# Score vectors of a graph-attention head: loaded as one row and spread over the partitions by GpSimd, in a one-core graph layer

## The chip, the core and the metric

One core of one Trainium2 chip runs the whole layer. The metric is the device time in microseconds; three runs of the kernel before gave 181.89, 181.91 and 182.68 us, median 181.91. Its engines are TensorE (matmul), VectorE, ScalarE, GpSimd and SyncE, which here only issues DMAs; each has its own instruction stream, and they wait for each other through semaphores. The profile shortens them to PE, DVE, ACT, POOL and SP; PEld is TensorE's loading of the stationary operand, and a q behind a name (SPq) is an engine's issue queue.

## The reference, cut to what matters

x is 128 nodes by 768; there are 4096 edges (src, dst) among the 128 nodes. With xn the layer norm of x, the layer adds to x two things computed from xn, and then a small feed-forward net.

```
# graph attention, first layer: 8 heads of 768, W1 is 768 x 6144
h       = (xn @ W1).reshape(128, 8, 768)
alpha_s = einsum('nhc,hc->nh', h, a_src)      # one score vector of 768 a head
alpha_d = einsum('nhc,hc->nh', h, a_dst)      # and a second one
e       = leaky_relu(alpha_s[src] + alpha_d[dst]);  softmax over the edges into each dst
out     = elu(sum over edges of softmax * h[src] + b1)
# second layer: the same with one head, W2 is 6144 x 768, no elu
# beside it: linear attention of 12 heads of 64, relu features of 256, from xn @ qkv_w.T,
#            then @ proj_w.T + proj_b
# at the end: x + gelu(layernorm(x) @ w_in.T + b_in) @ w_out
```

So nine times (eight heads and the second layer) a 128x768 result is multiplied with two vectors of 768 and summed along the row. These are the score vectors that the change is about.

## The kernel before, in words

All data are fp32. The weights are 120 blocks of 128x768, called steps. A group of six steps makes one 128x768 product: `ORDER` is h0 q k h1 v h2 h3 h4 h5 l0 h6 l1 h7 l2 l3 l4 l5 l6 l7 out, where h is a head of the first layer, l a part of the second layer's product, q, k, v and out the linear attention's. Each block is loaded by SyncE (L286) into one of 12 buffers `raw`, in the order of the steps.

A step is done in one of two ways. Nine steps (`WHOLE`) are one fp32 pass. The other 111 are split: ScalarE copies the block rounded to fp32r into `w_hi` (L352), VectorE subtracts to get the rest `w_lo` (L542), and TensorE does three passes of the cheaper kind, hi x hi, hi x lo, lo x hi (L765). Each pass is two products of 128x384. There are seven buffers of `w_hi` and of `w_lo`. `xT_hi` and `xT_lo` are the same two parts of the turned input, used by h, q, k and v; `ao_hi` and `ao_lo` those of the turned attention output, used by out alone.

Each engine's order is written out: a loop over the 120 steps puts every other piece of work at a fixed step. In ScalarE's stream the split of step i+6 comes at the end of round i, in VectorE's that of step i+5; so VectorE can be at most that far ahead of TensorE. ScalarE's `take` (L375) copies a head's product to `h`. VectorE's `scores` (L570) then makes two products of `h` with `vecs`, each with a sum along the row; the first gives `source_ready`, the second `alpha_ready`. The rest of a head's chain (row, add_scores, maximum, exponent, normalise, turn, aggregate, elu) is spread over the rounds behind by `HEAD_AT` and `BESIDE_AT`. For q and k ScalarE copies the product to `qk` (L451), and TensorE turns it (L682) two steps later. At step 82 TensorE turns the attention output, and ScalarE and VectorE make `ao_hi` (L467) and `ao_lo` (L658) of it.

SyncE's stream is a loop over the loads u. From u = 12 on it waits until the buffer's old block has been used (`lo_done` for a split step). The score vectors are one more load in this stream (L301 to L306): one DMA broadcasts the two vectors of a head to all 128 partitions of `vecs`. There is one buffer: from the second on the issue waits for `alpha_ready` of the head before. The first stands behind load 16 (`FIRST_VECS_AFTER`), those of the other heads behind load FIRST[g] + 13, that of the second layer behind load 105.

GpSimd does a few small things at the start, `rstd` of the input's layer norm (L333), the clearing of `w_cent` (L342) when k has been turned, and `rstd` of the last layer norm near the end; between the last two it is idle.

Of the kernel before, what the change touches and what calls it, by code (L numbers as in the profile page):

```python
# [9 lines left out]
F32R = mybir.dt.float32r  # L10
# [3 lines left out]
P = 128  # L14
D = 768
HEADS = 8
# [27 lines left out]
FIRST = [sum(n for _, _, n in GROUPS[:g]) for g in range(len(GROUPS))]  # L44
# [50 lines left out]
PIECES = ((0, 1), (1, 3), (3, TB))  # L95
COUNT_AT, COUNTED_AT, SCALED_AT = 4, 10, 17
L2_VECS_AFTER = 105
ROWS_AFTER, SMALLS_AFTER, VECS_AFTER, FIRST_VECS_AFTER = 6, 18, 13, 16
ROW_SPLIT_AT, LOW_ROWS_AT = 2, 4


# [5 lines left out]
def build_gps_layer(nc, x, src, dst, w1, w2, qkv, proj, vectors, b1, rows, pm, w_in, b_in, w_out, out):  # L107
    ctx = ExitStack()
    with ctx:
        def sb(name, shape, dt=F32):  # L110
            return ctx.enter_context(nc.sbuf_tensor(name, shape, dt))
# [4 lines left out]
        def sem(name):  # L116
            return ctx.enter_context(nc.semaphore(name))
# [8 lines left out]
        xT_hi = sb("xT_hi", [P, TB, P], F32R)  # L126
        xT_lo = sb("xT_lo", [P, TB, P], F32R)
        x_sb = sb("x_sb", [P, D])
        h = sb("h", [P, 2, D])
        ao_hi = sb("ao_hi", [P, D], F32R)  # L130
        ao_lo = sb("ao_lo", [P, D], F32R)
        vecs = sb("vecs", [P, 2, D])
        yt = sb("yt", [P, D])
        et = sb("et", [P, D])
        hf = sb("hf", [P, D])
# [2 lines left out]
        dump = sb("dump", [P, D])  # L138
# [77 lines left out]
        count_psum, count_ready = sem("count_psum"), sem("count_ready")  # L216
        step_done, hi_done, lo_done = sem("step_done"), sem("hi_done"), sem("lo_done")
        h_ready = sem("h_ready")
        vecs_landed, alpha_ready = sem("vecs_landed"), sem("alpha_ready")
        source_ready, row_psum, score_ready = sem("source_ready"), sem("row_psum"), sem("score_ready")  # L220
        top_ready, expo_ready, att_ready = sem("top_ready"), sem("expo_ready"), sem("att_ready")
        rden_ready, relu_ready = sem("rden_ready"), sem("relu_ready")
# [19 lines left out]
        def weight_view(u):  # L242

            g, j = STEPS[u * STEPS_PER_LOAD]
            kind, n, _ = GROUPS[g]
            table, col = {"head": (w1, n * D), "q": (qkv, 0), "k": (qkv, D), "v": (qkv, 2 * D),
                          "layer2": (w2, 0), "out": (proj, 0)}[kind]
            if kind == "layer2":
                j += n * TB
            return table[j * P:(j + STEPS_PER_LOAD) * P, col:col + D].rearrange("(t p) c -> p t c", p=P)  # L250

        def raw_of(s):
            u = s // STEPS_PER_LOAD
            return raw[:, u % RAW, s % STEPS_PER_LOAD, :]
# [12 lines left out]
        @block_.sync  # L267
        def _(sp):
            sp.dma_start(x_sb[:, 0:HALF], x[:, 0:HALF]).then_inc(x_landed, 16)
            sp.dma_start(ends[:, 0, :], src).then_inc(edges_landed, 16)  # L270
            row_arrays = [(row_sb[0:ROWS, :], rows), (row_sb[LOW:LOW + ROWS, :], rows)]
            smalls = [(pm_sb[0:MD, :], pm), (pm_sb[MD:P, :], pm), (b1_sb[:, :, :], b1)]
            ffn_arrays = [(b_in_sb[k:k + HID, :], b_in) for k in (0, HALF_ROWS)]
            ffn_arrays += [(w_out_sb[a * HALF_ROWS:a * HALF_ROWS + HID, :], w_out[:, a * HALF:(a + 1) * HALF]) for a in range(2)]
            for u in range(LOADS):
                if u >= RAW:

                    old = [s for s in range((u - RAW) * STEPS_PER_LOAD, (u - RAW + 1) * STEPS_PER_LOAD)]
                    split = [s for s in old if SPLIT[s]]
                    whole = [s for s in old if not SPLIT[s]]  # L280
                    if split:
                        sp.wait_ge(lo_done, SPLITS_BY[split[-1]])
                    if whole:
                        sp.wait_ge(step_done, whole[-1] + 1)
                if u >= SINGLE_LOADS:
                    sp.dma_start(raw[:, u % RAW, :, :], weight_view(u)).then_inc(raw_landed[u % RAW], 16)  # L286
                else:
                    for s in range(u * STEPS_PER_LOAD, (u + 1) * STEPS_PER_LOAD):
                        sp.dma_start(raw_of(s), weight_view(u)[:, s % STEPS_PER_LOAD, :]).then_inc(first_landed[s], 16)
                if u == ROWS_AFTER:  # L290
                    sp.wait_ge(rows_clear, 1)
                    for tile, where in row_arrays:
                        sp.dma_start(tile, where).then_inc(rows_landed, 16)
                if u == FFN_LOADS_AT:
                    sp.wait_ge(ffn_clear, 2)
                    for tile, where in ffn_arrays:
                        sp.dma_start(tile, where).then_inc(ffn_landed, 16)
                if u == SMALLS_AFTER:
                    for tile, where in smalls:
                        sp.dma_start(tile, where).then_inc(small_landed, 16)  # L300
                for c, g in CHAINS:  # L301
                    if u == (FIRST_VECS_AFTER if c == 0 else FIRST[g] + VECS_AFTER if c < HEADS else L2_VECS_AFTER):
                        if c:
                            sp.wait_ge(alpha_ready, c)
                        sp.dma_start(vecs[:, :, :], vectors[c:c + 1].partition_broadcast(P)
                                     ).then_inc(vecs_landed, 16)  # L306
            sp.wait_ge(high_half_ready, 1)
            sp.dma_start(out[:, HALF:D], yt[:, HALF:D]).then_inc(stored, 16)
            sp.wait_ge(stored, 32)


        @block_.gpsimd
        def _(pool):
            def pick_row(r):
                nc.gpsimd.tensor_scalar(pick[:, r, :], ones[:, :], ident[:, r:r + 1], ident[:, LOW + r:LOW + r + 1],
                                        ALU.mult, ALU.add).then_inc(pick_ready, 1)

            nc.gpsimd.memset(minus_half[:, :], -0.5).then_inc(const_ready, 1)
            nc.gpsimd.memset(eps[:, :], FEATURE_EPS).then_inc(const_ready, 1)
            nc.gpsimd.memset(minus_one[:, :], -1.0).then_inc(const_ready, 1)  # L320
            nc.gpsimd.memset(ones[:, :], 1.0).then_inc(const_ready, 1)
            pool.wait_ge(const_ready, 4)

            nc.gpsimd.affine_select(out=ident[:, :], in_=ones[:, :], compare_op=ALU.is_equal, fill=0.0,
                                    base=0, pattern=[[-1, P]], channel_multiplier=1).then_inc(ident_ready, 1)
            nc.gpsimd.iota(column[:, :, :], [[1, P], [0, HOT_PAIR]], base=0, channel_multiplier=0,
                           allow_small_or_imprecise_dtypes=True).then_inc(column_ready, 1)
            pool.wait_ge(ident_ready, 1)
            for r in range(2):
                pick_row(r)  # L330
            for n in range(2):
                pool.wait_ge(var_ready, n + 1)
                nc.gpsimd.tensor_tensor(rstd[:, :], vpe[:, :], minus_half[:, :], ALU.pow).then_inc(rstd_ready, 1)  # L333
                if n == 0:
                    for r in range(2, 4):
                        pick_row(r)
                    pool.wait_ge(pick_ready, 4)

                    nc.gpsimd.tensor_scalar(pick[:, 3, :], pick[:, 3, :].bitcast(F32), ident[:, ROWS - 1:ROWS],
                                            ident[:, LOW + ROWS - 1:LOW + ROWS], ALU.add, ALU.add).then_inc(pick_ready, 1)  # L340
                    pool.wait_ge(qkT_psum, 2)
                    nc.gpsimd.memset(w_cent[:, :, :], 0.0).then_inc(clear_parts, 1)  # L342


        @block_.scalar
# [143 lines left out]
        def _(dve):  # L489
# [80 lines left out]
            def scores(c):  # L570

                def dot(a):
                    return nc.vector.tensor_tensor_reduce(out=dump[:, :], in0=h[:, c % 2, :], in1=vecs[:, a, :],  # L573
                                                          scale=1.0, scalar=0.0, op0=ALU.mult, op1=ALU.add,
                                                          accum_out=alpha[:, a:a + 1])
                dve.wait_ge(h_ready, c + 1)
                dve.wait_ge(vecs_landed, 16 * (c + 1))
                if c:
                    dve.wait_ge(score_ready, c)
                    dve.wait_ge(row_psum, c)  # L580
                dot(0).then_inc(source_ready, 1)
                dve.wait_ge(source_ready, c + 1)
                dot(1).then_inc(alpha_ready, 1)
# [48 lines left out]
            for i in range(len(STEPS)):  # L632
# [15 lines left out]
                if i == CENTRE_AT:  # L648

                    dve.wait_ge(clear_parts, 1)  # L650
                    for k in (0, HALF_ROWS):
                        nc.vector.scalar_tensor_tensor(out=w_cent[:, :, k:k + HID],
                                                       in0=w_total[:, :].unsqueeze(1).broadcast_to([P, TB, HID]),
# [291 lines left out]
```

## Time and profile before

| | |
|---|---|
| median of three runs | 181.91 us (181.89 to 182.68) |
| the profiled execution | 181.65 us, span 179.9 us |
| TensorE busy | 173.9 us, 97% |
| VectorE busy | 159.3 us, 89% |
| ScalarE busy | 143.2 us, 80% |
| GpSimd busy | 6.9 us, 4% |
| DMA | 55.75 MB, mean 310 GB/s |
| clock granted to TensorE | full in all 40 slices |

The span is the time from the first to the last event of the profiled execution; its device time is 1.75 us longer. Busy shares add up an engine's instructions; matmuls are pipelined, and their ends are modelled. GpSimd's spans are rough. A window row gives, for a stretch of time, how long each engine was busy in it. Where the chain of waits names an engine and a line, the end of the kernel hung on that instruction; where it names a DMA, on that transfer.

### The profile page before, as it was taken

The page shows a single profiled execution, that of the slowest core. Times are in us where ns is not written, and L with a number is a line of the kernel's source. Part 1 is how long each engine was busy: PE and PEld are TensorE (multiplying, and loading weights), DVE is VectorE, ACT ScalarE, POOL GpSimd, SP SyncE. Part 2 cuts the span into 40 slices and gives each one's busy share as a digit, 9 for nine tenths or more (in the row PEclk, how much of TensorE's full clock was granted, in tenths as well). Part 3 has the DMA queues.
Part 4 walks back from the last instruction along what each step waited for, and adds up shares of the span by engine and source line. Part 5 has one row for each costly group of instructions (what it writes and reads, how often), then busy time and mean ns, then how long its engine had stood idle before and what let it go on. Part 6 is the DMA issues. An engine that isn't in the chain of part 4 may idle for free.

```text
span 179.9 us, 3056 instructions
## 1 busy us (share of the span) xinstructions
PE 173.9 (97%) x1055; PEld 160.5 (89%) x1055; DVE 159.3 (89%) x266; ACT 143.2 (80%) x252; POOL 6.9 (4%) x18
## 2 busy tenths in 40 slices
PE   7999999899999999999999999999999999999992
PEld 7769999798989987989989799999999999999760
DVE  3899996998999989999996999999999899999361
ACT  3149958987999986798988989987999999784631
POOL 7500000100000000000000000000000000000010
PEclk9999999999999999999999999999999999999999
DMA  5999999999999999989997399999999999920002
GB/s 148 326 400 402 405 368 385 402 408 397 402 406 404 342 342 380 359 297 287 409 399 308 78 347 384 318 261 390 342 284 292 342 391 409 396 97 0 0 0 87
DMA packets 20178, 55.75 MB, mean 310 GB/s; under 512 B 2778, under 2 KB 3642, under 8 KB 20164
## 3 DMA queue, kind: packets, MB, share of 16 engines
q1 hardware_dynamic: 19588, 55.02, 83.4%
q10 hardware_dynamic: 576, 0.56, 1.0%
q8 instruction: 8, 0.13, 0.3%
q14 instruction: 6, 0.05, 0.1%
HBM read 55.17 MB, written 0.39 MB: 309 GB/s over the span
## 4 chain that ended last, share of the span: by engine, by line
PE 78%; DMA 11%; DVE 3%; SPq 3%; ACT 2%; issue 1%; ACTq 0%
PE acc L765 59%; DMA raw<-in_w_dram 7%; PE wk L805 6%; DMA raw<-in_qkv_dram 4%; PE wk L815 4%; PE small L829 3%; SPq L286 2%; PE small L838 1%; DVE w_lo L542 1%; ACT w_hi L352 1%; PE wk L682 1%; PE small L891 1%; PE plane L797 1%; DVE hf L666 1%; PE plane L793 1%
## 5 line engine op out<-in xcount | busy, mean ns | idle before, releaser
L542 DVE TENSOR_TENSOR w_lo<-raw,w_hi 128x768 fp32r<-128x768 f32 x111 | 100.7, 951 | 4.8 <-ACT w_hi L352 4.6
L352 ACT CAST w_hi<-raw 128x768 fp32r<-128x768 f32 x111 | 90.7, 850 | 8.8 <-DMA raw<-in_qkv_dram 3.2
L765 PE MATMUL acc<-w_hi,xT_hi 128*128 128x384 f32 x114 | 32.0, 362 | 0.0
L765 PE MATMUL acc<-w_hi,xT_lo 128*128 128x384 f32 x114 | 29.2, 336 | 0.0
L765 PE MATMUL acc<-w_lo,xT_hi 128*128 128x384 f32 x114 | 29.1, 336 | 0.0
L765 PE MATMUL acc<-w_hi,hid_hi 128*128 128x384 f32 x96 | 25.7, 348 | 0.0
L765 PE MATMUL acc<-w_hi,hid_lo 128*128 128x384 f32 x96 | 24.4, 335 | 0.0
L765 PE MATMUL acc<-w_lo,hid_hi 128*128 128x384 f32 x96 | 24.4, 335 | 0.0
L765 PEld LDWEIGHTS acc<-w_hi,xT_hi 128*128 128x128 f32 x114 | 19.4, 189 | 2.3 <-issue 0.7
L765 PEld LDWEIGHTS acc<-w_hi,xT_lo 128*128 128x128 f32 x114 | 20.6, 188 | 0.0
L765 PEld LDWEIGHTS acc<-w_lo,xT_hi 128*128 128x128 f32 x114 | 20.6, 188 | 0.0
L573 DVE CUSTOM_DVE_ANT_0 dump<-h,vecs 128x768 f32<-128x768 f32 x18 | 17.2, 957 | 2.0 <-ACT h L375 1.2
L765 PEld LDWEIGHTS acc<-w_hi,hid_lo 128*128 128x128 f32 x96 | 17.3, 188 | 0.0
L765 PEld LDWEIGHTS acc<-w_lo,hid_hi 128*128 128x128 f32 x96 | 17.3, 188 | 0.0
L765 PEld LDWEIGHTS acc<-w_hi,hid_hi 128*128 128x128 f32 x96 | 16.5, 189 | 0.8 <-issue 0.7
L406 ACT ACTIVATE yt<-wk,b_sb 128x128 f32<-128x128 f32 x48 | 13.3, 386 | 0.4 <-PE wk L805 0.4
L765 PE MATMUL acc<-raw,xT 128*128 128x384 f32 x36 | 12.8, 493 | 0.1
L805 PE MATMUL wk<-attT,h 128*128 128x128 f32 x96 | 12.0, 275 | 0.0
L805 PEld LDWEIGHTS wk<-attT,h 128*128 128x128 f32 x96 | 11.8, 191 | 0.0
L765 PEld LDWEIGHTS acc<-raw,xT 128*128 128x128 f32 x36 | 6.4, 190 | 3.9 <-ACT xT L363 0.4
L375 ACT COPY h<-acc 128x768 f32<-128x768 f32 x9 | 7.2, 802 | 1.2 <-PE acc L765 1.2
L414 ACT ACTIVATE et<-yt,columns 128x768 f32<-128x768 f32 x8 | 7.9, 990 | 0.0
(122 smaller groups left out, 187.3 us busy)
## 6 DMA issues: line engine op xcount, KB each, us to landing
raw<-in_w_dram SPq DMA_DIRECT2D x96, 384.0 KB, 6.3
raw<-in_qkv_dram SPq DMA_DIRECT2D x18, 384.0 KB, 9.9
vecs<-in_vectors_dram SPq DMA_DIRECT2D x9, 768.0 KB, 6.4
raw<-in_proj_dram SPq DMA_DIRECT2D x6, 384.0 KB, 5.1
x_sb<-in_x_dram SPq DMA_DIRECT2D x1, 192.0 KB, 2.9
x_sb<-in_x_dram ACTq DMA_DIRECT2D x1, 192.0 KB, 3.2
out_dram<-yt ACTq DMA_DIRECT2D x1, 192.0 KB, 2.1
out_dram<-yt SPq DMA_DIRECT2D x1, 192.0 KB, 2.3
```

Source lines behind the costliest of these rows:

```text
L286: sp.dma_start(raw[:, u % RAW, :, :], weight_view(u)).then_inc(raw_landed[u % RAW], 16)
L352: nc.scalar.copy(w_hi[:, n % PARTS, :], raw_of(s)).then_inc(hi_done, 1)
L375: nc.scalar.copy(halves(h[:, c % 2, :]), blocks(acc[BANK[g]])).then_inc(h_ready, 1)
L406: last = nc.scalar.activation(yt[:, t * P:(t + 1) * P], block(wk, t), ACT.Identity, bias=b1_sb[:, c, t:t + 1], scale=1.0)
L414: nc.scalar.activation(et[:, :], yt[:, :], ACT.Exp, bias=minus_one[:, 0:1], scale=1.0).then_inc(elu_exp_ready, 1)
L542: nc.vector.tensor_tensor(w_lo[:, n % PARTS, :], raw_of(s), w_hi[:, n % PARTS, :].bitcast(F32), ALU.subtract).then_inc(lo_done, 1)
L573: return nc.vector.tensor_tensor_reduce(out=dump[:, :], in0=h[:, c % 2, :], in1=vecs[:, a, :], scale=1.0, scalar=0.0, op0=ALU.mult, op1=AL ...
L666: nc.vector.tensor_tensor(hf[:, c0:c1], acc[BANK[G_OUT]][:, a, 0:c1 - c0], x_sb[:, c0:c1], ALU.add).then_inc(res_ready, 1)
L765: last = nc.tensor.matmul(bank[:, a, 0:c1 - c0], left, right[:, c0:c1], start=opens and k == 0, stop=closes and k == len(passes) - 1)
L805: last = nc.tensor.matmul(block(wk, t), h[:, c % 2, cols], attT[:, :], start=True, stop=True)
L815: last = nc.tensor.matmul(wk[:, h, m * MF:(m + 1) * MF], pm_sb[rows_, m * P:(m + 1) * P], qkT[rows_, t, :, :].rearrange("p a n -> p (a n)" ...
L829: last = nc.tensor.matmul(small[:, h * P:(h + 1) * P], feats[:, h, k_at:k_at + P], feats[:, h, q_at:q_at + P], start=(m == 0), stop=(m == 1))
```

## The change

SyncE loads the two vectors of a head as one row of 1536 floats into one partition of a new tile `vec_rows`. Four partitions of it are used in turn (0, 32, 64, 96), each with a semaphore of its own. The rows of heads 0 to 3 stand behind loads 8 to 11; the others stand where the broadcasts stood, and wait for `vecs_ready` of four rows before instead of `alpha_ready` of the head before. GpSimd then spreads the row over all partitions of `vecs` with `partition_broadcast`, when the row has landed and both scores of the head before are made. The first is issued ahead of the clearing of `w_cent`, the other eight behind it. VectorE waits for `vecs_ready` in place of the DMA. `ao_hi` and `ao_lo` are no tiles any more, but views of `xT_hi` and `xT_lo`.

```diff
--- before.py
+++ after.py
@@ -95,7 +95,8 @@
 PIECES = ((0, 1), (1, 3), (3, TB))
 COUNT_AT, COUNTED_AT, SCALED_AT = 4, 10, 17
 L2_VECS_AFTER = 105
-ROWS_AFTER, SMALLS_AFTER, VECS_AFTER, FIRST_VECS_AFTER = 6, 18, 13, 16
+ROWS_AFTER, SMALLS_AFTER, VECS_AFTER, FIRST_VECS_AFTER = 6, 18, 13, 8
+VEC_ROWS, VEC_STRIDE = 4, 32
 ROW_SPLIT_AT, LOW_ROWS_AT = 2, 4
 
 
@@ -126,10 +127,11 @@
         xT_hi = sb("xT_hi", [P, TB, P], F32R)
         xT_lo = sb("xT_lo", [P, TB, P], F32R)
         x_sb = sb("x_sb", [P, D])
+        ao_hi = xT_hi[:, :, :].rearrange("p t n -> p (t n)")
+        ao_lo = xT_lo[:, :, :].rearrange("p t n -> p (t n)")
         h = sb("h", [P, 2, D])
-        ao_hi = sb("ao_hi", [P, D], F32R)
-        ao_lo = sb("ao_lo", [P, D], F32R)
-        vecs = sb("vecs", [P, 2, D])
+        vecs = sb("vecs", [P, 2 * D])
+        vec_rows = sb("vec_rows", [P, 2 * D])
         yt = sb("yt", [P, D])
         et = sb("et", [P, D])
         hf = sb("hf", [P, D])
@@ -216,7 +218,7 @@
         count_psum, count_ready = sem("count_psum"), sem("count_ready")
         step_done, hi_done, lo_done = sem("step_done"), sem("hi_done"), sem("lo_done")
         h_ready = sem("h_ready")
-        vecs_landed, alpha_ready = sem("vecs_landed"), sem("alpha_ready")
+        vec_row_landed, vecs_ready, alpha_ready = [sem(f"vec_row_landed{i}") for i in range(VEC_ROWS)], sem("vecs_ready"), sem("alpha_ready")
         source_ready, row_psum, score_ready = sem("source_ready"), sem("row_psum"), sem("score_ready")
         top_ready, expo_ready, att_ready = sem("top_ready"), sem("expo_ready"), sem("att_ready")
         rden_ready, relu_ready = sem("rden_ready"), sem("relu_ready")
@@ -299,11 +301,12 @@
                     for tile, where in smalls:
                         sp.dma_start(tile, where).then_inc(small_landed, 16)
                 for c, g in CHAINS:
-                    if u == (FIRST_VECS_AFTER if c == 0 else FIRST[g] + VECS_AFTER if c < HEADS else L2_VECS_AFTER):
-                        if c:
-                            sp.wait_ge(alpha_ready, c)
-                        sp.dma_start(vecs[:, :, :], vectors[c:c + 1].partition_broadcast(P)
-                                     ).then_inc(vecs_landed, 16)
+                    if u == (FIRST_VECS_AFTER + c if c < VEC_ROWS else FIRST[g] + VECS_AFTER if c < HEADS else L2_VECS_AFTER):
+                        if c >= VEC_ROWS:
+                            sp.wait_ge(vecs_ready, c - VEC_ROWS + 1)
+                        at = VEC_STRIDE * (c % VEC_ROWS)
+                        sp.dma_start(vec_rows[at:at + 1, :], vectors[c:c + 1].rearrange("c a d -> c (a d)")
+                                     ).then_inc(vec_row_landed[c % VEC_ROWS], 16)
             sp.wait_ge(high_half_ready, 1)
             sp.dma_start(out[:, HALF:D], yt[:, HALF:D]).then_inc(stored, 16)
             sp.wait_ge(stored, 32)
@@ -325,6 +328,13 @@
                                     base=0, pattern=[[-1, P]], channel_multiplier=1).then_inc(ident_ready, 1)
             nc.gpsimd.iota(column[:, :, :], [[1, P], [0, HOT_PAIR]], base=0, channel_multiplier=0,
                            allow_small_or_imprecise_dtypes=True).then_inc(column_ready, 1)
+            def spread_vecs(c):
+                pool.wait_ge(vec_row_landed[c % VEC_ROWS], 16 * (c // VEC_ROWS + 1))
+                if c:
+                    pool.wait_ge(alpha_ready, c)
+                at = VEC_STRIDE * (c % VEC_ROWS)
+                nc.gpsimd.partition_broadcast(vecs[:, :], vec_rows[at:at + 1, :]).then_inc(vecs_ready, 1)
+
             pool.wait_ge(ident_ready, 1)
             for r in range(2):
                 pick_row(r)
@@ -338,8 +348,11 @@
 
                     nc.gpsimd.tensor_scalar(pick[:, 3, :], pick[:, 3, :].bitcast(F32), ident[:, ROWS - 1:ROWS],
                                             ident[:, LOW + ROWS - 1:LOW + ROWS], ALU.add, ALU.add).then_inc(pick_ready, 1)
+                    spread_vecs(0)
                     pool.wait_ge(qkT_psum, 2)
                     nc.gpsimd.memset(w_cent[:, :, :], 0.0).then_inc(clear_parts, 1)
+                    for c in range(1, HEADS + 1):
+                        spread_vecs(c)
 
 
         @block_.scalar
@@ -570,11 +583,11 @@
             def scores(c):
 
                 def dot(a):
-                    return nc.vector.tensor_tensor_reduce(out=dump[:, :], in0=h[:, c % 2, :], in1=vecs[:, a, :],
+                    return nc.vector.tensor_tensor_reduce(out=dump[:, :], in0=h[:, c % 2, :], in1=vecs[:, a * D:(a + 1) * D],
                                                           scale=1.0, scalar=0.0, op0=ALU.mult, op1=ALU.add,
                                                           accum_out=alpha[:, a:a + 1])
                 dve.wait_ge(h_ready, c + 1)
-                dve.wait_ge(vecs_landed, 16 * (c + 1))
+                dve.wait_ge(vecs_ready, c + 1)
                 if c:
                     dve.wait_ge(score_ready, c)
                     dve.wait_ge(row_psum, c)
```

## Rows read from the trace of the kernel before

**Rows 1.** The page: busy us (share of the span) and instructions of an engine.

```profile
PE 173.9 (97%) x1055; PEld 160.5 (89%) x1055; DVE 159.3 (89%) x266; ACT 143.2 (80%) x252; POOL 6.9 (4%) x18
```

**Rows 2.** Windows: stretch, busy PE, PEld, DVE, ACT, POOL, clock, DMA share, GB/s.

```profile
34.20:170.00 135.80, 135.80 (x837) 128.01 (x838) 127.94 (x213) 118.38 (x215) 0.74 (x1) 1.00 0.87 319
15.00:35.00 20.00, 19.32 (x132) 18.96 (x130) 17.61 (x25) 16.90 (x24) 0.00 (x0) 1.00 1.04 392
35.00:50.00 15.00, 15.00 (x90) 14.36 (x89) 13.95 (x26) 12.97 (x26) 0.74 (x1) 1.00 1.03 402
50.00:153.00 103.00, 103.00 (x649) 97.05 (x648) 98.64 (x165) 93.60 (x173) 0.00 (x0) 1.00 0.94 338
```

**Rows 3.** Waits: who waited for whom, us in total, times, longest.

```profile
PE wk L682 <- ACT qk L451: 0.7, 1, 0.7
...
SPq L305 <- DVE alpha L573: 17.9, 4, 5.2
```

**Rows 4.** The chain of waits in order of time: start, us, what.

```profile
20.81 11.75 DMA raw<-in_w_dram
...
33.31 0.80 ACT qk L451
...
34.16 0.88 PE wk L682 x6
...
139.67 23.93 PE acc L765 x138
```

**Rows 5.** The page: DMA issues, KB each, median us to landing.

```profile
vecs<-in_vectors_dram SPq DMA_DIRECT2D x9, 768.0 KB, 6.4
```

**Rows 6.** Timeline of SyncE's issues: start, us, what, count.

```profile
6.60 8.19 SPq L286 DMA_DIRECT2D raw<-in_qkv_dram  x10
14.83 0.43 SPq L305 DMA_DIRECT2D vecs<-in_vectors_dram  x1
```

**Rows 7.** Timeline of ScalarE: start, us, instruction, idle before and its releaser.

```profile
14.65 0.83 ACT L352 CAST w_hi<-raw 128x768 fp32r<-128x768 f32 x1 [0.38 <-DMA raw<-in_qkv_dram]
...
29.73 3.68 ACT L352 CAST w_hi<-raw 128x768 fp32r<-128x768 f32 x4
```

**Rows 8.** Timeline of GpSimd, at the start and the clearing of w_cent.

```profile
1.43 1.51 POOL L326 IOTA column<- 128x256 bf16 x1
...
5.92 0.45 POOL L315 TENSOR_SCALAR pick<-ones,ident 128x128 fp32r<-128x128 f32 x1
...
7.03 0.83 POOL L339 TENSOR_SCALAR pick<-pick,ident 128x128 fp32r<-128x128 f32 x1
...
35.10 0.74 POOL L342 MEMSET qk<- 128x768 f32 x1 [27.25 <-PE wk L682]
```

**Rows 9.** Timeline of VectorE: start, us, instruction, count.

```profile
5.97 0.49 DVE L525 TENSOR_SCALAR hf<-x_sb,mv,rstd 128x128 f32<-128x128 f32 x1 [0.67 <-POOL rstd L333]
...
18.95 0.96 DVE L542 TENSOR_TENSOR w_lo<-raw,w_hi 128x768 fp32r<-128x768 f32 x1
...
60.32 0.08 DVE L573 DVE_READ_ACCUMULATOR2_ANT alpha<- 128x1 f32 x1
...
66.94 0.96 DVE L573 CUSTOM_DVE_ANT_0 dump<-h,vecs 128x768 f32<-128x768 f32 x1 [0.39 <-ACT h L375]
...
151.83 12.24 DVE L542 TENSOR_TENSOR w_lo<-raw,w_hi 128x768 fp32r<-128x768 f32 x14
```

**Rows 10.** Groups of VectorE by shape: busy us, mean ns, idle before.

```profile
L525 DVE TENSOR_SCALAR hf<-x_sb,mv,rstd 128x384 f32<-128x384 f32 x1 | 0.5, 465 | 0.0
...
L525 DVE TENSOR_SCALAR hf<-x_sb,mv,rstd 128x256 f32<-128x256 f32 x1 | 0.4, 399 | 0.0
```

**Rows 11.** Single lines of VectorE: count, duration ns min/median/max, first and last start.

```profile
L509 DVE TENSOR_TENSOR scratch<-column,endf x8: 677/679/745, 7.3 to 13.3; 128x1024 bf16<-128x1024 bf16 x8
...
L573 DVE CUSTOM_DVE_ANT_0 dump<-h,vecs x18: 951/958/960, 34.5 to 165.5; 128x768 f32<-128x768 f32 x18
```

**Rows 12.** Timeline of TensorE at the fifth split step.

```profile
20.50 0.51 PE L765 MATMUL acc<-w_hi,xT_hi 128*128 128x384 f32 x2
```

## The prediction

> **What bounds the kernel now.** I read the busy shares first: TensorE is busy 173.9 us of a span of 179.9, VectorE 159.3 [rows 1]. Then the windows: from 34.2 to 170 TensorE is busy 135.80 of 135.80 us, at full granted clock; from 15 to 35 it is busy 19.32 of 20, so 0.68 us are missing there [rows 2]. The waits name them: TensorE waited 0.7 us, once, for ScalarE's copy of `qk` (L451) before turning k (L682) [rows 3]. The chain of waits says why that copy was late: a weight load issued at 20.81 lands 11.75 us later, ScalarE splits that weight, and only then, at 33.31, comes the copy, which stands behind it in its fixed order [rows 4]. The load took that long because the queue was full: the DMA share is 1.04 in 15:35 and 1.03 in 35:50, against 0.94 from 50 on [rows 2]. SyncE waited 17.9 us, in four waits, at the issue of `vecs` [rows 3], with weight loads behind it; but TensorE never idles after 34.2, so those waits cost nothing at the end.
>
> The bound is therefore TensorE's own work, and what a faster supply can give back is that one hole. What can hurt is VectorE: it makes each `w_lo`, at most five steps ahead, and is busy 98.64 of 103 us between 50 and 153 [rows 2].
>
> **The traffic removed.** Nine broadcasts of 768 KB [rows 5] become nine rows of 6 KB, 7.0 MB less. The first is issued at 14.83 [rows 6], ahead of the loads of steps 17 and later, the one that lands at 32.55 among them. At the 392 GB/s of 15:35 [rows 2] its 786,432 bytes take 2.0 us. So that load lands near 30.5, and its split and the copy of `qk` come up to 2 us sooner, where 0.7 is enough. TensorE doesn't wait for it before it turns k (at 34.16 now [rows 4]): 0.68 us less. What is late next? Nothing that I find: its next holes are in the tail, after 170, which this change leaves alone. The eight later broadcasts gone make the loads behind them earlier, which only deepens a lead. Gain: 0.68 us, once.
>
> **The issues added and moved on SyncE.** Four row loads now stand behind weight loads 8 to 11, the first eight steps earlier than before. Ten weight issues take 8.19 us from 6.60 on, and a `vecs` issue takes 0.43 [rows 6], so four more are 1.7 us of issue time. They meet a queue that is behind: at 14.65 ScalarE still waits for the weight of step 7 [rows 7], which was issued near 6.6. Cost 0; if the queue had run dry it would be up to 1.7 us. SyncE's later row loads wait for a broadcast of three heads ago instead of for the scores just made; what is queued behind them is weight loads, and they gain. Row 0 lands with load 8, near 15.7 (one load of 1.0 us behind step 7's).
>
> **The broadcasts on GpSimd.** No row here shows this operation. Its result is 128x1536. A memset of 128x768 takes 0.74 us, twice that is 1.5. A `tensor_scalar` of 128 columns takes 0.45, 5.4 us by its rate, and iota 1.51 for 256 columns, 9.1 us [rows 8]. I take 1.5, since its output too needs no arithmetic, and keep up to 9.1. On GpSimd, the first one stands ahead of the clearing of `w_cent`, which nobody needs before step 100; the last ends long before the `rstd` of the tail. A broadcast may start when both scores of the head before are made, and has to be done at the next head's first score. The tightest room is from 60.40 to 66.94, 6.5 us [rows 9]. Cost of the new wait 0, as long as a broadcast takes less than that.
>
> **VectorE while GpSimd reads.** This is the uncertain term. VectorE's splits and scores read two tensors of SBUF each. Overlaps in the trace are few. `hf` 128x128 started at 5.97 [rows 9], 0.05 us behind a GpSimd `tensor_scalar` [rows 8], and took 0.49 us, where 128x256 took 399 ns and 128x384 465 [rows 10]; by their slope 128 columns are 0.33, so it lost 0.15 us. The first of eight `scratch` began at 7.3 inside GpSimd's `pick` (7.03, 0.83 us) [rows 8]; the longest of the eight is 745 ns against a median of 679: 0.07 us lost at most. The clearing of `w_cent`, 0.74 us from 35.10 on, lay over the first two score products, and all eighteen are between 951 and 960 ns: nothing lost [rows 8, 11]. Bounds for one broadcast: nothing, to its whole length. I take 0.15 us, the larger loss measured, 1.4 us over nine.
>
> Is that covered? VectorE is idle 2.39 us in 15:35, 1.05 in 35:50 and 4.36 in 50:153 [rows 2]. Its lead is thinnest at two places. At the start, the fifth split is made by 19.91 [rows 9] and TensorE takes it at 20.50 [rows 12]: 0.6 us. At the end, 138 products take 23.93 us from 139.67 on [rows 4], 1.04 a step, so step 105 begins at 154.2; VectorE starts its `w_lo` at 151.83 (the 14 of that row and one at the end are the last fifteen) [rows 9] and has it by 152.8: 1.4 us. All that it may lose before 153 is 7.8 + 1.4 = 9.2 us, 1.02 for each of nine broadcasts, and over the first one 0.6. Both are far above 0.15. Cost 0.
>
> **`ao_hi` and `ao_lo` in `xT_hi` and `xT_lo`.** The last head's steps (72 to 77) are over when the attention output is turned, at step 82. The same instructions and waits: 0.
>
> **The sum.** The profiled execution is 181.65 us, 179.9 of it span. 181.65 - 0.68 + 0 = 180.97. The median of the runs is 181.91, 0.26 above it; the same edit there gives 181.2 us.
>
> **Rival one: GpSimd holds VectorE for the length of each broadcast (slower).** Then nine lengths b stand against the 9.2 us of cover, and above b = 1.02 us VectorE sets the end: 181.9 + 9 b - 9.2. With b = 1.5 that is 186.2, with 2.1 it is 191.6, with 5.4 it is 221. For it: the losses measured have its sign, the short operations may have held VectorE only while their 128 columns were read, VectorE is 96% busy in 50:153, and each row that bounds b from above gives more than 1.02. Against it: a GpSimd operation of 0.83 us cost VectorE 0.07. The Trainium skill (SBUF — State Buffer, section "SBUF: two separate sides") has this as a rule: VectorE with two SBUF inputs and a GpSimd operation that reads SBUF take a shared port pair by an exclusive lock, for the whole instruction, and the loser is fully blocked. By that rule the time would be this rival's, 186.2 or more. The trace does not decide it: a full block of `scratch` until `pick` was done would have cost it 0.56 us, not 0.07.
>
> **Rival two: the spread vectors come late.** At iota's rate a broadcast is 9.1 us, 2.6 more than the tightest room. No more than four heads follow each other that closely, so VectorE would wait 10.4 us at most. Against it stand 4.4 + 1.4 us of cover from 50 on and 2.0 of lead won at the start; 2.6 are left at most, and half of it gives 182.5. For it is that no row prices the operation; against it that only the slowest GpSimd row leads here.
>
> **Rival three: it doesn't do what it says.** The splits ahead of the copy of `qk` are held by something else than the load, such as the seven buffers of `w_hi`, and the hole stays: 181.9. For it: ScalarE runs four splits in 3.68 us from 29.73 on with no wait named [rows 7]. Against it, the chain names the load.
>
> **How the numbers follow.** The forecast 0.42; rival one 0.34; rival two 0.06; rival three 0.10; a partial hold of 0.3 to 1.0 us a broadcast, costing 0 to 0.4 us at the start, 0.08. A measurement of this kernel tells 0.5% (0.91 us) from no change. The forecast's gain is 0.37%; of its 0.42 I give 0.08 to over 0.5%, 0.34 to within. Same: 0.34 + 0.10 + 0.06 (of the partial hold) + 0.02 (of rival two) = 0.52. Slower: 0.34 + 0.02 + 0.04 = 0.40. Faster: 0.08. The forecast's own range is 180.7 to 182.0; the whole one reaches into rival one up to b = 2.1 and leaves out its longer broadcasts and a larger gain: 180.7 to 192.
>
> **What would show it.** Right: TensorE busy all of 15:35; `w_lo` still near 951 ns and evenly spaced; each broadcast under 6.5 us; SyncE without waits at the row loads. Wrong: `w_lo` longer, or with gaps between, while GpSimd is busy, and TensorE waiting for it (rival one); VectorE idle before the scores, released by GpSimd (rival two); 0.7 us still before the turning of k (rival three). What would make the forecast wrong is one number above all, the time that VectorE loses in a broadcast: over 1.02 us and the sign turns.

## The result and the profile after

The changed kernel takes 187.35 us in the median of four runs (187.08 to 188.17), the kernel before 182.3 us in the runs beside it: a ratio of 1.030, 95% interval 1.027 to 1.033. The prediction said 181.2 us, a small gain that can't be told from none. The time lies in its range of 180.7 to 192 us only because that range was stretched into rival one; it went the other way, 5 us slower. The profiled execution took 187.24 us, 185.5 of it span.

The page of the changed kernel: its busy shares, and two groups of instructions (busy us and mean ns in front of the second bar). They answer to [rows 1].

```profile
PE 175.8 (95%) x1055; PEld 160.3 (86%) x1055; DVE 170.4 (92%) x266; ACT 143.2 (77%) x252; POOL 27.3 (15%) x27
...
L555 DVE TENSOR_TENSOR w_lo<-raw,w_hi 128x768 fp32r<-128x768 f32 x111 | 108.1, 1022 | 1.5 <-ACT w_hi L365 1.5
...
L336 POOL PARTITION_BROADCAST vecs<-vec_rows x9 | 20.4, 2268 | 104.9 <-DMA vec_rows<-in_vectors_dram 68.0
```

VectorE does the same 266 instructions and is busy 170.4 us instead of 159.3. A `w_lo` (L542 before, L555 now) takes 1022 ns in the mean instead of 951. The nine broadcasts are new: 2.27 us each. The windows of the changed kernel, with the columns of [rows 2]:

```profile
15.00:35.00 20.00, 19.36 (x134) 18.84 (x131) 18.98 (x27) 17.71 (x24) 2.17 (x1) 1.00 1.04 390
35.00:50.00 15.00, 15.00 (x91) 14.35 (x89) 14.93 (x23) 12.32 (x25) 5.34 (x3) 1.00 0.98 367
50.00:153.00 103.00, 99.50 (x623) 92.28 (x622) 101.44 (x158) 89.29 (x168) 13.62 (x6) 1.00 0.78 260
```

TensorE had no idle time between 50 and 153; now it has 3.5 us there, though the DMA share has fallen from 0.94 to 0.78. Where the time goes is in the timelines of the changed kernel: three broadcasts and what VectorE did beside them (start, us, instruction).

```profile
61.45 1.80 POOL L336 PARTITION_BROADCAST vecs<-vec_rows  x1 [14.01 <-DVE alpha L586]
70.52 2.37 POOL L336 PARTITION_BROADCAST vecs<-vec_rows  x1 [7.27 <-DVE alpha L586]
81.68 2.37 POOL L336 PARTITION_BROADCAST vecs<-vec_rows  x1 [8.80 <-DVE alpha L586]
...
61.61 3.18 DVE L555 TENSOR_TENSOR w_lo<-raw,w_hi 128x768 fp32r<-128x768 f32 x2
...
70.27 0.95 DVE L555 TENSOR_TENSOR w_lo<-raw,w_hi 128x768 fp32r<-128x768 f32 x1
...
71.14 2.42 DVE L621 SCALAR_TENSOR_TENSOR hid_lo<-hf,hid_hi 128x768 fp32r<-128x768 f32 x1
...
82.31 1.75 DVE L606 CUSTOM_DVE_ANT_0 score<-expo,count 128x128 f32<-128x128 f32 x1
```

Under each broadcast exactly one instruction of VectorE is longer: a pair of `w_lo` takes 3.18 us where a pair takes 1.82, `hid_lo` 2.42 for 0.95, the small product of `normalise` 1.75 for 0.29. That is 1.36 to 1.47 us each; the first broadcast, at 16.61, costs 0.88, since VectorE was idle from 17.11 to 17.62, waiting for `w_hi`. By the means of the page (111 x 71 ns of `w_lo`, 8 x 181 of `hid_lo`, 18 x 159 of the two small products) they are 12.2 us in all. The `w_lo` that runs when a broadcast begins, at 70.27, is not longer. There the broadcast is: 2.37 us, where the one at 61.45, which met no such instruction, took 1.80. So the two engines wait for each other, each for the instruction that the other has running.

What TensorE waited for, in the changed kernel's timeline (in brackets the idle time before and its releaser):

```profile
21.48 0.62 PE L778 MATMUL acc<-w_hi,xT_hi 128*128 128x384 f32 x2 [0.64 <-DVE w_lo L555]
74.45 0.33 PE L810 MATMUL plane<-ident,att 128*128 128x128 f32 x1 [1.72 <-ACT att L404]
76.10 1.58 PE L818 MATMUL wk<-attT,h 128*128 128x128 f32 x12 [0.25 <-DVE scratch L633]
87.67 1.58 PE L818 MATMUL wk<-attT,h 128*128 128x128 f32 x12 [0.90 <-DVE scratch L633]
123.82 0.66 PE L851 MATMUL small<-scratch,pair_att 128*128 128x65 f32 x4 [0.39 <-ACT pair_att L436]
141.64 0.33 PE L810 MATMUL plane<-ident,att 128*128 128x128 f32 x1 [0.24 <-ACT att L404]
174.54 0.33 PE L810 MATMUL plane<-ident,att 128*128 128x128 f32 x1 [0.34 <-ACT att L404]
```

The wait before the turning of k [rows 3] is gone, as forecast. In its place stand seven that the kernel before doesn't have, 4.5 us together. The span is 5.6 us longer: 3.8 us are this idle time less the old hole, and some 1.9 us stand in the page as TensorE being busy longer (175.8 us for 173.9) with the same instructions. The modelled ends of the products hide a part of each wait: TensorE's weight loading waited 0.97 us at 21 and 2.05 at 74. Only the first of the seven is a wait for a `w_lo`. The largest begins with the held `hid_lo`: it stands ahead of `normalise` in VectorE's order, ScalarE's `att` waits for that, and TensorE, whose order puts the turning of `att` before the next step, waits for `att`.

### The profile page after: what moved, and what is told of

The parts are those of the page before. It is cut to its first block, busy times and chain, and to the rows that moved or that the text cites. A ratio compares the mean times of both kernels' runs of the same rounds, so it can differ in the third digit from the quotient of the medians.

```text
span 185.5 us, 3077 instructions
## 1 busy us (share of the span) xinstructions
PE 175.8 (95%) x1055; PEld 160.3 (86%) x1055; DVE 170.4 (92%) x266; ACT 143.2 (77%) x252; POOL 27.3 (15%) x27
## 4 chain that ended last, share of the span: by engine, by line
DVE 61%; PE 18%; ACT 5%; issue 5%; DMA 5%; SPq 3%; DVEq 0%; ACTq 0%
DVE w_lo L555 40%; PE acc L778 10%; DVE dump L586 7%; DMA raw<-in_qkv_dram 5%; DVE hid_lo L621 3%; ACT w_hi L365 3%; DVE hf L615 2%; PE wk L818 2%; SPq L288 2%; DVE scratch L633 2%; PE wk L828 2%; DVE score L606 2%; PE small L842 1%; ACT yt L419 1%; DVE score L600 1%
## 5 line engine op out<-in xcount | busy, mean ns | idle before, releaser
L555 DVE TENSOR_TENSOR w_lo<-raw,w_hi 128x768 fp32r<-128x768 f32 x111 | 108.1, 1022 | 1.5 <-ACT w_hi L365 1.5
L365 ACT CAST w_hi<-raw 128x768 fp32r<-128x768 f32 x111 | 89.8, 846 | 5.8 <-PE acc L778 2.3
L778 PE MATMUL acc<-w_hi,xT_hi 128*128 128x384 f32 (+2 forms) x126 | 36.2, 365 | 0.6 <-DVE w_lo L555 0.6
L336 POOL PARTITION_BROADCAST vecs<-vec_rows x9 | 20.4, 2268 | 104.9 <-DMA vec_rows<-in_vectors_dram 68.0
L778 PE MATMUL acc<-w_hi,xT_lo 128*128 128x384 f32 (+2 forms) x126 | 32.6, 336 | 0.0
L778 PE MATMUL acc<-w_lo,xT_hi 128*128 128x384 f32 (+2 forms) x126 | 32.5, 336 | 0.0
L778 PEld LDWEIGHTS acc<-w_hi,xT_hi 128*128 128x128 f32 x126 | 21.4, 190 | 3.8 <-issue 1.2
L778 PEld LDWEIGHTS acc<-w_lo,xT_hi 128*128 128x128 f32 x126 | 22.6, 188 | 0.4 <-issue 0.2
L778 PEld LDWEIGHTS acc<-w_hi,xT_lo 128*128 128x128 f32 x126 | 22.6, 188 | 0.3
L818 PE MATMUL wk<-attT,h 128*128 128x128 f32 x96 | 12.2, 276 | 1.1 <-DVE scratch L633 1.1
L621 DVE SCALAR_TENSOR_TENSOR hid_lo<-hf,hid_hi 128x768 fp32r<-128x768 f32 x8 | 9.1, 1132 | 0.0
```

The costliest lines, as they stand in the source:

```text
L336: nc.gpsimd.partition_broadcast(vecs[:, :], vec_rows[at:at + 1, :]).then_inc(vecs_ready, 1)
L365: nc.scalar.copy(w_hi[:, n % PARTS, :], raw_of(s)).then_inc(hi_done, 1)
L555: nc.vector.tensor_tensor(w_lo[:, n % PARTS, :], raw_of(s), w_hi[:, n % PARTS, :].bitcast(F32), ALU.subtract).then_inc(lo_done, 1)
L621: nc.vector.scalar_tensor_tensor(out=hid_lo[:, at, :].rearrange("p t n -> p (t n)"), in0=hf[:, :], scalar=-1.0, in1=hid_hi[:, at, :].rearr ...
L778: last = nc.tensor.matmul(bank[:, a, 0:c1 - c0], left, right[:, c0:c1], start=opens and k == 0, stop=closes and k == len(passes) - 1)
L818: last = nc.tensor.matmul(block(wk, t), h[:, c % 2, cols], attT[:, :], start=True, stop=True)
```

## The experiments

Theory H is the prediction's first rival: each broadcast holds VectorE. Rival R, named after the result, is that something else in the change costs, the rows, their places in SyncE's stream or the shared tiles.

**The broadcasts left out** (`no_spread`). `vecs` is filled once with a constant; VectorE waits for that and for the landed row, and SyncE's later row loads wait for the scores of a head instead of for its broadcast.

```diff
-                    spread_vecs(0)
+                    nc.gpsimd.memset(vecs[:, :], 0.01).then_inc(vecs_ready, 1)
...
-                    for c in range(1, HEADS + 1):
-                        spread_vecs(c)
```

> The changed kernel with the nine broadcasts of GpSimd left out: vecs is filled once with a constant, VectorE waits for the landed row only; the rows, their issues, the removed traffic and the ao views stay. The scores are so computed from a constant instead of the score vectors. Theory H (GpSimd's broadcasts hold VectorE, some 1.47 us each, and all of the loss is there): the loss vanishes and the hole of 0.68 us before the turning of k is gone, about 181.2 us, ratio 0.996 to the kernel before. Rival R (row loads, their place in SyncE's stream or the ao views cost): stays above 183.5.

180.8 us, ratio 0.9945 (0.9925 to 0.9965), which is 1.0 us. The whole loss is gone and the change's other parts together are a gain. In its windows TensorE is busy without a gap where it had 19.32 of 20 us [rows 2]:

```profile
15.00:35.00 20.00, 20.00 (x138) 19.93 (x136) 19.43 (x29) 17.89 (x26) 0.74 (x1) 1.00 1.04 386
```

The span is 0.9 us shorter, against 0.68 forecast. The hole was priced by the wait of TensorE's products; the profile of before has the wait of its weight loading for the same copy of `qk` at 1.00 us, and the end moved by about that:

```profile
34.16 0.64 PEld L682 LDWEIGHTS wk<-ident,qk 128*128 128x128 f32 x6 [1.00 <-ACT qk L451]
```

**The broadcasts alone** (`spread_beside`), beside the kernel before, into a tile that nobody reads; and two other GpSimd operations in their place (`memset_beside`, `copy_beside`). The broadcast and the copy read a part of `hid_lo` that was cleared for it (`source_row` and `source` below), and VectorE writes that part only after the ninth has run. `ao_hi` and `ao_lo` are views here too.

```diff
+            def extra_work(c):
+                if c:
+                    pool.wait_ge(alpha_ready, c)
+                    pool.wait_ge(extra_done, c)
+                else:
+                    pool.wait_ge(raw_landed[8], 16)
+                nc.gpsimd.partition_broadcast(extra[:, :], source_row).then_inc(extra_done, 1)
...
+                nc.gpsimd.memset(extra[:, :], 0.0).then_inc(extra_done, 1)
...
+                nc.gpsimd.tensor_copy(extra[:, :], source).then_inc(extra_done, 1)
```

> The kernel before, DMA broadcasts and all, and beside them nine partition_broadcasts of 1536 elements into a tile that nobody reads, at the times of the changed kernel (after load 8 has landed, then after each alpha_ready). Nothing waits for them. Theory H: VectorE is held all the same, one two-input instruction 1.4 to 1.5 us longer per broadcast, and the time is that of the changed kernel or up to 1 us more, since the first DMA broadcast is still there: 187 to 188.5. Rival R: 182.

> As spread_beside, but each of the nine is a memset of 128x1536: as much written, nothing read. If the hold comes from GpSimd reading SBUF against VectorE's second SBUF input: no instruction of VectorE longer, 182.2 us (ratio 1.00). If any GpSimd work on SBUF holds VectorE: two-input instructions 1.2 to 1.5 us longer, 186 or more.

> As spread_beside, but each of the nine is a tensor_copy of 128x1536 by GpSimd, read from SBUF and written to the tile that nobody reads. If any GpSimd operation that reads SBUF holds VectorE's two-input instructions: one instruction longer per copy, by about the time of the read (1.3 us or more), and 186 to 189. If only partition_broadcast does: 182.2, w_lo at 951 ns.

The broadcast: 188.68 us, ratio 1.037 (1.034 to 1.041), a little above the 187 to 188.5 expected. Its last three don't fall where those of the changed kernel do, for there is no row to wait for: they start at 94, 115 and 133 us, against 100, 119 and 148. The memset: 182.06, ratio 1.000 (0.998 to 1.003). The copy: 187.14, ratio 1.030 (1.026 to 1.034). Timelines of `memset_beside`:

```profile
47.09 1.38 POOL L338 MEMSET extra<- 128x1536 f32 x1 [8.07 <-DVE alpha L587]
...
46.95 3.56 DVE L556 TENSOR_TENSOR w_lo<-raw,w_hi 128x768 fp32r<-128x768 f32 x4
```

and of `copy_beside`:

```profile
61.78 1.48 POOL L338 COPY extra<-hid_lo 128x1536 f32<-128x1536 f32 x1 [14.05 <-DVE alpha L589]
70.57 2.13 POOL L338 COPY extra<-hid_lo 128x1536 f32<-128x1536 f32 x1 [7.30 <-DVE alpha L589]
...
61.84 0.29 DVE L644 TENSOR_TENSOR scratch<-small,mrec 128x128 f32<-128x128 f32 x1
...
71.29 2.22 DVE L626 SCALAR_TENSOR_TENSOR hid_lo<-hf,hid_hi 128x768 fp32r<-128x768 f32 x1
```

Under the memset four `w_lo` take the 3.56 us that they always take; under the copy `hid_lo` is 1.27 us longer. The `scratch` at 61.84 starts inside the first copy shown and takes its usual 0.29 us; one of its two inputs, `small`, lies in PSUM. So it is no property of `partition_broadcast`: a GpSimd operation that reads SBUF holds VectorE's instructions with two inputs there, one that only writes doesn't. H stands. R falls with `no_spread`. The Trainium skill (SBUF — State Buffer, section "SBUF: two separate sides") states it as an exclusive lock on a shared port pair, which VectorE with two SBUF inputs and a GpSimd operation that reads SBUF take from each other for the whole instruction. The traces agree on what contends: 1.47 and 1.27 us of hold for the two that read, 0 for the one that writes. They don't show it held for the whole instruction: the `hid_lo` held in the changed kernel ends at 73.56, so its usual 0.95 us begin at 72.61, 0.28 before the broadcast's reported end at 72.89.

**Half of the columns** (`half_spread`). Both products read the first vector.

```diff
-                nc.gpsimd.partition_broadcast(vecs[:, :], vec_rows[at:at + 1, :]).then_inc(vecs_ready, 1)
+                nc.gpsimd.partition_broadcast(vecs[:, 0:D], vec_rows[at:at + 1, 0:D]).then_inc(vecs_ready, 1)
```

> The changed kernel with each broadcast cut to 768 of the 1536 elements; both products use the first vector. If the hold goes by columns: 0.7 to 0.8 us per broadcast instead of 1.47, the instruction that is held 1.7 us for a w_lo; time between 182 and 184. If a fixed part dominates (a lock for the call, library code): hold above 1.2 us and the time within 1 us of 187.4.

181.93 us, ratio 1.002 (0.999 to 1.004), just under the 182 to 184 expected. The same instruction of `normalise` that took 1.75 us takes 1.00 in the timeline of `half_spread`, beside a broadcast of 1.62:

```profile
79.39 1.00 DVE L606 CUSTOM_DVE_ANT_0 score<-expo,count 128x128 f32<-128x128 f32 x1
...
78.76 1.62 POOL L336 PARTITION_BROADCAST vecs<-vec_rows  x1 [7.93 <-DVE alpha L586]
```

The hold is 0.71 us for 768 columns and 1.46 for 1536: it goes by columns, with no fixed part to be seen. One of the nine half broadcasts, at 96.23, held nothing: VectorE's next instruction ran first, and then VectorE was idle. Halving the broadcasts took 5.4 us off the changed kernel, where leaving them out took 6.55: the short holds that are left cost 1.1 us in all, the greater part of them is covered.

**Where a hold costs.** The prediction set all holds against one cover of 9.2 us. Four kernels ask whether it matters where they fall. In three of them some broadcasts are replaced by a memset of one column:

```diff
                     for c in range(1, HEADS + 1):
+                        if c in (4, 5):    # (1, 2, 3) and (6, 7, 8) in the others
...
+                            nc.gpsimd.memset(columns[:, c + 2:c + 3], 0.0).then_inc(vecs_ready, 1)
+                        else:
                             spread_vecs(c)
```

> The changed kernel without two of its nine broadcasts, those for heads 4 and 5 (a memset of one column stands for each; these two heads are scored with the vectors of head 3). Theory P (a hold costs only where it delays an instruction that TensorE then waits for in its order: the first one, and these two, ahead of the normalising of heads 2 and 3): the holes of 1.7, 0.25 and 0.9 us at 74 to 88 go with all that follows from them, 3.3 to 3.7 us less than the changed kernel: 183.7 to 184.1. Theory C (all holds draw on one common cover of 9.2 us, as the prediction had it): two of nine, 2.9 us of 12.5 held, are saved once the cover is used up, 184.5 at least 1 us of cover unused; an even share of the loss would be 1.2 us, 186.1.

> The changed kernel without the broadcasts for heads 1, 2 and 3 (a memset of one column stands for each; these heads are scored with the vectors of head 0). Theory U (uniform: held time costs its own length wherever it falls, once some 6 us of it are covered, as the runs so far fit): 4.3 us less, 183.0 to 183.4. Theory S (serial: what counts is how late VectorE is at the places where TensorE waits for it, 74 and 87 us first, and lateness is carried on to them from before): the three holds lie before those places, so 3 to 4 us less, 183.4 to 184.4.

> The changed kernel without the broadcasts for heads 6, 7 and the second layer (they keep the vectors of head 5). Theory U: 4.4 us less again, 183.0 to 183.4. Theory S: the holes at 21, 74 and 87 stay, 3.7 us by then; only what is lost behind 99 us can be saved, at most 1.9 us: 185.4 to 186.5.

| left out | held time removed | median, us | saved of 187.35 |
|---|---|---|---|
| 4, 5 | 2.9 us | 184.43 | 2.9 |
| 1, 2, 3 | 4.3 us | 185.69 | 1.7 |
| 6, 7, 8 | 4.4 us | 185.68 | 1.7 |

Two holds cost all of their length, the six others 0.57 us each in the mean; by the intervals of their ratios each figure is good to some 0.7 us, but the slowest run of the first row, 184.60, is still 0.5 us faster than the fastest of the other two, 185.11. The first row alone did not decide: 184.43 lies above the 183.7 to 184.1 of theory P, and fits theory C, whose holds cost their own length once the cover is used up. But by C the second and the third row would be the cheapest kernels, near 183.0, so one common cover falls. For 1, 2, 3 both of my ranges missed (183.0 to 183.4 and 183.4 to 184.4): I had VectorE's lateness carried on to the hole at 74. In its timeline of TensorE that hole is 0.43 us instead of 1.72, but the one at 86 is as it was:

```profile
73.05 0.33 PE L815 MATMUL plane<-ident,att 128*128 128x128 f32 x1 [0.43 <-ACT att L409]
...
86.26 1.58 PE L823 MATMUL wk<-attT,h 128*128 128x128 f32 x12 [0.87 <-DVE scratch L638]
```

VectorE's idle time had taken most of the early holds up: in 35:50 and 50:68 it is 1.01 and 1.45 us in `without_1_2_3`, 0.07 and 0.10 in the changed kernel. In `without_6_7_8` nothing is lost any more behind 98, by its windows:

```profile
98.00:153.00 55.00, 55.00 (x349) 52.78 (x349) 52.09 (x83) 51.18 (x94) 0.30 (x3) 1.00 0.82 276
```

The holes ahead of it stayed, and 185.68 lies in the range of theory S. This kernel's profile shows one more cost, which the changed kernel's doesn't. After 1.80 us without a product at 74, where the changed kernel's profile has 1.72, the clock granted to TensorE is at the lower of its two levels, 1.2 GHz, for 3.4 us:

```profile
75.80:79.20 3.40, 3.15 (x16) 3.16 (x15) 3.40 (x5) 0.92 (x2) 0.00 (x0) 0.50 0.83 247
```

Twelve products of the aggregate there take 2.90 us instead of 1.58. The two runs of this kernel with a mean clock of 0.991 took 186.14 and 185.77 us, the two at full clock 185.59 and 185.11; by these the three broadcasts are worth 2.0 us. The profile of `spread_beside` has the same dip after 1.88 us without a product, and the slowest of the changed kernel's four runs, 188.17 us, has a mean clock of 0.986. So a hold can cost more than the wait that it makes.

**Three broadcasts moved** (`spread_placed`).

```diff
                 if c:
                     pool.wait_ge(alpha_ready, c)
+                    if c in (4, 5):
+                        pool.wait_ge(feat_ready, c - 2)
+                else:
+                    pool.wait_ge(lo_done, 13)
```

> The changed kernel with three broadcasts placed elsewhere, none left out: the first waits for the 13th w_lo, where VectorE's lead is 2 us, those of heads 4 and 5 for the features of the second and third pair, so that they come behind the normalising and the features and hold a w_lo with 3 us of lead. Theory P: the holes at 21, 74 and 87 go (0.6, 2.0 and 0.9 us) though VectorE is held as long as before, 12.5 us in all; 183.2 to 184.2. Theory C: the same sum of holds against the same cover, no change: 187.4. The broadcasts should still end before the next head's first score; if one is late VectorE waits for it and 184 to 186 comes out.

187.13 us, ratio 1.030 (1.026 to 1.035): nothing won, where theory P had 183.2 to 184.2 and theory C 187.4. TensorE's timeline shows the holes moved, not gone:

```profile
39.40 0.59 PE L782 MATMUL acc<-w_hi,xT_hi 128*128 128x384 f32 x2 [0.57 <-DVE w_lo L559]
...
73.32 0.33 PE L814 MATMUL plane<-ident,att 128*128 128x128 f32 x1 [0.43 <-ACT att L408]
...
86.53 1.58 PE L822 MATMUL wk<-attT,h 128*128 128x128 f32 x12 [0.89 <-DVE scratch L637]
...
109.00 1.58 PE L822 MATMUL wk<-attT,h 128*128 128x128 f32 x12 [0.88 <-DVE scratch L637]
```

The hole at 21 became one at 39, it seems because the first broadcast took the lead that the second needed; the 1.72 at 74 became 0.43, and 0.88 appeared at 109. Delaying a hold behind one product that is waited for puts it ahead of the next; from 50 to 100 VectorE has 0.38 us of idle time in which to make it good. Theory P, as I put it, falls. What fits all the runs is that the place decides only as far as VectorE comes to idle before the next product that TensorE waits for; no run was made to test that alone.

**The gain without the loss.** If the 2.0 us of the first DMA broadcast made the hole, moving it behind the load that was late should be enough: one constant of the kernel before, to 22 and to 20.

```diff
-ROWS_AFTER, SMALLS_AFTER, VECS_AFTER, FIRST_VECS_AFTER = 6, 18, 13, 16
+ROWS_AFTER, SMALLS_AFTER, VECS_AFTER, FIRST_VECS_AFTER = 6, 18, 13, 22
```

> The kernel before with one constant changed: the first DMA broadcast of vecs stands behind load 22 instead of load 16. If the 2.0 us of its transfer were what made the load of step 22 late, the hole of 0.68 us at 33.5 goes: 181.5 to 181.7 us, ratio 0.996, as long as vecs lands before the first score at 34.5. If something else holds the copy of qk: 182.2, or more where the first score waits.

> The kernel before with its first DMA broadcast behind load 22 instead of 16, in five rounds. Its single profile has no hole before the turning of k and 0.16 us at 41.7. If the hole was worth its 0.68 us: ratio 0.996 to 0.998, interval below 1. If it doesn't show at the end: 1.000.

> The same with the first DMA broadcast behind load 20. The load of step 22 has the 2.0 us of it ahead again, so the hole before the turning of k should be there as before: ratio 1.000, unless the two loads that now precede it are what ScalarE was late for; then 0.997.

With 22: ratio 0.9986 (0.9960 to 1.0012) in ten runs and 1.0000 (0.9979 to 1.0022) in twelve more. With 20: 0.9990 (0.9968 to 1.0011). No gain that can be told from none. TensorE's timelines of `first_later_5` and of `first_20`:

```profile
42.03 0.62 PE L765 MATMUL acc<-w_hi,xT_hi 128*128 128x384 f32 x2 [0.42 <-DVE w_lo L542]
```

```profile
33.75 0.88 PE L682 MATMUL wk<-ident,qk 128*128 128x128 f32 x6 [0.27 <-ACT qk L451]
```

With 22 the hole is gone from its place, and one of 0.42 us (0.16 in the other profile) stands at 42. Ahead of it ScalarE waits 0.83 us for a load, where it waited 0.60 before without a hole; that the moved transfer made the difference fits, but isn't shown. With 20 the hole is still there, but 0.27 us instead of 0.68. The queue is full until 50 (a DMA share of 1.03 in 35:50 [rows 2]), so that a transfer moved within it would delay another load; `no_spread`, which takes it out, has neither hole.

## Why the prediction was wrong

- **The bound and the hole**: right. With the traffic gone and no broadcast in its place TensorE has no hole from 15 to 35. The gain was mis-sized, 0.68 us forecast and 1.0 measured in the ratio of `no_spread` (0.9 in the spans).
- **The issues on SyncE, the rows, the shared tiles**: cost 0, right: `no_spread` has them all and is faster than before. SyncE's wait for the scores is gone.
- **The broadcast itself**: 1.80 us alone and 2.27 in the mean, 1.5 forecast. It never came late: VectorE waited for no broadcast. Rival two didn't happen.
- **VectorE while GpSimd reads**: here it failed. I took 0.15 us a broadcast from overlaps of 128 columns, covered and so at cost 0; it is 1.47 us, ten times that. The rows of before could not bound it: the hold goes by the columns read, and those operations read few. The forecast should have scaled their losses with the columns, 0.15 x 12 = 1.8 us. The clearing of `w_cent`, which I counted against a hold, only writes, and `memset_beside` shows that this is why it cost nothing.
- **The cover**: mis-sized too. With 12.2 us held and a cover of 9.2 us rival one's sum gives 184.9; 187.35 was measured, 2.4 more. Against `no_spread` the 12.2 us of holds cost 6.55, so 5.6 us of them were covered. I had added VectorE's idle time up to 153 and its lead there as one store and looked only at the lead in `w_lo`. The chain of scores and the features of the linear attention have their own, shorter leads, and TensorE stood at them first, at 74 and 87. Of the idle time in 50:153, 1.56 us were left unused even so.
- **The chances**: rival one, at 0.34, was the course that it took, by its mechanism and its sign; of its place it had one of the seven waits, for it looked for TensorE to wait for a `w_lo`. I let two short overlaps weigh more against it than VectorE's 96% in 50:153 for it.

## What to carry to other kernels

In this kernel, work moved to GpSimd was not free of VectorE. If it reads SBUF, count its read time, by columns, as time of VectorE wherever that engine has two SBUF inputs, and put it where VectorE idles. Price an overlap by the length of the read, not by the loss seen under a short operation. And a cover isn't a sum over the kernel: follow each product of the slowed engine that the bounding engine waits for, the chains as well as the main stream, to the place where the lead is shortest.

## What the runs showed of the hardware

A `partition_broadcast` of one row of 1536 floats takes 1.80 us when it meets nothing, and 2.37 when it has to wait for a VectorE instruction with two SBUF inputs; the first of the nine was no slower (2.17 us). It holds VectorE 0.71 us for 768 columns and 1.46 to 1.47 for 1536, some 0.95 ns a column; a `tensor_copy` of 128x1536 takes 1.48 us and holds it 1.27. Of the nine broadcasts and the nine copies each held one instruction, never several by a share: the broadcasts for 1.36 to 1.47 us but for the first (0.88), the copies for 1.25 to 1.27 but for one (1.07). That the span of a broadcast is 0.3 us more than its hold, I have not explained. TensorE's granted clock was 0.50 for 3.4 us behind 1.80 and 1.88 us without a product, in the profiles of `without_6_7_8` and `spread_beside`, and stayed full behind 1.72 us in the changed kernel's; what decides it, the runs don't show.
